# Head outputs of the second attention layer stored dim by dim instead of head by head

## The chip, the cores and the metric

The kernel runs on one core of one Trainium2 chip. The metric is the device time of one execution in microseconds; a time given for a kernel is the median of its runs.

## What is computed

The reference is a small audio tower of two transformer layers over 64 clips of 25 tokens (1600 tokens of 192 numbers). The part that matters here is the attention of the second layer. After the softmax its output of every head is weighted by a "log probability" that compares the twelve heads with each other:

```
product  = einsum('bhij,bhjd->bhid', softmax(q k^T * 64**-0.5), v)   # 12 heads of 64 dims
mean     = product.mean(over heads)
variance = product.var(over heads, ddof=1)
log_probs = -0.5 * (LOG2PI + log(variance) - 0.5 * (product - mean)**2 / variance)
log_probs = log_probs.sum(over d) - log(sqrt(variance)).sum(over d)   # one number per token and head
out = (log_probs * product) in heads, then @ w_out + b_out
```

For one token there are thus 12 x 64 = 768 numbers. Mean and variance are sums over the 12 heads for each of the 64 dims; the factor `log_probs` is a sum over the 64 dims for each of the 12 heads.

## The kernel before

The kernel is written with explicit engines and semaphores. Tokens are cut into 13 tiles (`NT`) of 125 rows (`ROWS`, five clips of 25 tokens), tokens on the partitions. After a front end (spectrum, embedding, first attention scores, about 110 us) comes one software pipeline of 13 tiles, up to about 505 us, and last the mixture of experts (28 slots of 128 tokens). The change lies in the pipeline alone.

In the pipeline every engine runs its own fixed list of stages per step (the call `pipeline(engine, [(stage, lag), ...], NT)`); at step s a stage with lag k works on tile s - k. The order of work on an engine is the order of this list, and engines wait for each other only through semaphores. VectorE's list is silu (lag 2), variance (5), quantise_y (2), gate_heads (5), router_max (6), row_max (3), add_attn0 (1), quantise (1), hidden_scales (1), router_prob (6), product (4), add_ffn_norm (2), mean_heads (4), add_attn1_norm (5).

The 768 numbers of a token lie in two tiles of `heads_mem`, `prod` and `dev`, both float32 and, before the change, head by head: element (h, d) at 64 h + d. Their way for one tile is:

- TensorE, `pv1` (L610): probabilities times values into two PSUM banks, 64 dims and a row sum for each head; after it, on the same engine, `project1` (L600) of the tile before and `v1` (L628, L632) of the next. `v1` writes the same banks and so waits for `prod`.
- VectorE, `product`: L1252 takes the reciprocals of the row sums, L1254 multiplies and writes `prod`.
- VectorE, `mean_heads`: L1262 sums the 12 heads for each dim (64 results), L1264 scales by 1/12.
- GpSimd, `deviation` (L1453): `dev` = `prod` - mean. ScalarE, `dev_square` (L931): squares it in place.
- VectorE, `variance`: L1269 sums the 12 heads for each dim, L1272 takes reciprocals.
- GpSimd, `scale_squares` (L1459): `dev` times these reciprocals.
- VectorE, `gate_heads`: L1278 sums the 64 dims of each head (12 results), L1282 makes the factor, L1284 multiplies `prod` by it in place.
- TensorE, `gated_turn` (L569): transposes `prod` in six blocks of 128 columns; ScalarE copies them to `outT`; `project1` (L600) multiplies block c by block c of the weight `wo1`.

Between these stand others that the prediction names: on VectorE L1213 and L1215 (quantise_y), L1192 and L1195 (silu), L1240 (row_max), L1306 (add_attn1_norm); on GpSimd L1416, a power of one or two numbers per row for the normalisations.

Of the kernel before, what the change touches and what calls it, by code (L numbers as in the profile page):

```python
# [20 lines left out]
SEQ, DIM = 25, 192  # L21
TOKENS = CLIPS * SEQ
ROWS = 5 * SEQ
# [4 lines left out]
HEADS = 12  # L28
D0 = DIM // HEADS
D1 = 64  # L30
INNER = HEADS * D1
# [106 lines left out]
def build(nc, frames, consts, melT, dct, w_proj, w_qkv0, w_in, g_in, w_out0, g_out,  # L138
          w_qkv1, w_out1, b_out, ln_w, w_router, experts, out, rows_dram):
    ctx = ExitStack()  # L140
    with ctx:
        def sb(name, shape, dt=F32):
            return ctx.enter_context(nc.sbuf_tensor(name, shape, dt))
# [23 lines left out]
        h = h_mem[0:ROWS, :].rearrange("p (t n) -> p t n", t=NT)  # L167
# [90 lines left out]
        prod = heads_mem[0:ROWS, 0:INNER]  # L258
        dev = heads_mem[0:ROWS, INNER:2 * INNER]
        mean64 = sb("mean64", [ROWS, D1])  # L260
        var64 = sb("var64", [ROWS, D1])
        ivar64 = sb("ivar64", [ROWS, D1])
        logv = sb("logv", [ROWS, D1])
        stats6 = sb("stats6", [ROWS, 6])
        rowmax, nmax, rsum, factor = (sb(n, [ROWS, HEADS]) for n in ("rowmax", "nmax", "rsum", "factor"))
# [63 lines left out]
        def chain(eng, name, t=0, steps=0, first=0, own=None):  # L329


            n = [first]
            chains.append((name, n, first + own if own else steps))

            def link(ins):
                n[0] += 1
                ins.then_inc(sem(name), 1)
                eng.wait_ge(sem(name), t * steps + n[0] if steps else n[0])
            return link
# [650 lines left out]
        def _(v):  # L990
# [11 lines left out]
            link = chain(v, "w_step")  # L1002
# [243 lines left out]
            def product(t):  # L1246

                link = chain(v, "heads_step", t, 2, own=1)
                v.wait_ge(sem("pv1_mm"), t + 1)
                pv = bank1234[0:ROWS, 2:4, 0:390].rearrange("p b (h d) -> p b h d", d=D1 + 1)  # L1250
                rs = rsum[:, :].rearrange("p (b h) -> p b h", b=2)
                link(v.reciprocal(rs.unsqueeze(3), pv[:, :, :, D1:D1 + 1]))  # L1252
                at_least(v, sem("gated_turned"), t)
                v.tensor_tensor(prod.rearrange("p (b h d) -> p b h d", b=2, h=6), pv[:, :, :, 0:D1],  # L1254
                                rs.unsqueeze(3).to_broadcast([ROWS, 2, 6, D1]), ALU.mult)\
                    .then_inc(sem("prod"), 1)

            def mean_heads(t):
                link = chain(v, "heads_step", t, 2, first=1, own=1)
                v.wait_ge(sem("prod"), t + 1)  # L1260
                at_least(v, sem("dev"), t)
                link(v.tensor_reduce(mean64[:, :], prod.rearrange("p (h d) -> p d h", h=HEADS),  # L1262
                                     AX.X, ALU.add))
                v.tensor_scalar(mean64[:, :], mean64[:, :], 1.0 / HEADS, None, ALU.mult)\  # L1264
                    .then_inc(sem("mean"), 1)

            def variance(t):
                v.wait_ge(sem("sq"), t + 1)
                v.tensor_reduce(var64[:, :], dev.rearrange("p (h d) -> p d h", h=HEADS),  # L1269
                                AX.X, ALU.add).then_inc(sem("var64"), 1)  # L1270
                v.wait_ge(sem("var64"), t + 1)
                v.reciprocal(ivar64[:, :], var64[:, :]).then_inc(sem("ivar"), 1)  # L1272

            def gate_heads(t):

                link = chain(v, "gate_step", t, 2)
                v.wait_ge(sem("scaled"), t + 1)
                link(v.tensor_reduce(factor[:, :], dev.rearrange("p (h d) -> p h d", h=HEADS),  # L1278
                                     AX.X, ALU.add))
                v.wait_ge(sem("logvar"), t + 1)  # L1280

                link(v.tensor_scalar(factor[:, :], factor[:, :], 0.25 * (HEADS - 1),  # L1282
                                     small[0:ROWS, 40:41], ALU.mult, ALU.subtract))
                v.tensor_tensor(prod.rearrange("p (h d) -> p h d", h=HEADS),  # L1284
                                prod.rearrange("p (h d) -> p h d", h=HEADS),
                                factor[:, :].unsqueeze(2).to_broadcast([ROWS, HEADS, D1]),
                                ALU.mult).then_inc(sem("gated"), 1)

            def add_attn1_norm(t):
# [120 lines left out]
        @block.gpsimd  # L1410
        def _(g):
            def powers(name, a, n=1):

                def stage(t):
                    g.wait_ge(sem(name + "_var"), t + 1)
                    g.tensor_tensor(small[0:ROWS, a + n:a + 2 * n], small[0:ROWS, a:a + n],  # L1416
                                    C("minus_half", ROWS)[:, 0:n], ALU.pow)\
                        .then_inc(sem(name + "_rsqrt"), 1)
                return stage

            g.memset(w_all, 0.0).then_inc(sem("filled"), 1)
            g.memset(logmel, 1.0).then_inc(sem("filled"), 1)
            g.wait_ge(sem("in_const"), 16)
            g.wait_ge(sem("var0"), 1)
            g.tensor_tensor(rstd0[:, :], var0[:, :],
                            C("minus_half", ROWS)[:, 0:1].to_broadcast([ROWS, NT]), ALU.pow)\
                .then_inc(sem("rstd0"), 1)


            g.memset(row[:, :], 0.0).then_inc(sem("filled"), 1)  # L1430
            g.wait_ge(sem("abs0_mm"), 1)
            g.memset(vx[:, :, D1:D1 + 1], 1.0).then_inc(sem("filled"), 1)

            prod3 = prod.rearrange("p (h d) -> p h d", h=HEADS)
            dev3 = dev.rearrange("p (h d) -> p h d", h=HEADS)

            def add_bias(t):

                g.wait_ge(sem("x2"), t + 1)
                at_least(g, sem("x2_turned"), t)  # L1440
                g.tensor_tensor(x2[:, DIM:256], x2[:, 128:DIM], C("ones", ROWS)[:, 0:64], ALU.mult)\
                    .then_inc(sem("x2_dup"), 1)
                g.tensor_tensor(tile_of(h, t), tile_of(h, t), boutb[:, :], ALU.add)\
                    .then_inc(sem("h2_biased"), 1)

            def residual(t):
                g.wait_ge(sem("x3"), t + 1)
                g.tensor_tensor(h3, tile_of(h, t), h3, ALU.add).then_inc(sem("residual"), 1)

            def deviation(t):  # L1450

                g.wait_ge(sem("mean"), t + 1)
                g.tensor_tensor(dev3, prod3, mean64[:, :].unsqueeze(1).to_broadcast([ROWS, HEADS, D1]),  # L1453
                                ALU.subtract).then_inc(sem("dev"), 1)

            def scale_squares(t):

                g.wait_ge(sem("ivar"), t + 1)
                g.tensor_tensor(dev3, dev3, ivar64[:, :].unsqueeze(1).to_broadcast([ROWS, HEADS, D1]),  # L1459
                                ALU.mult).then_inc(sem("scaled"), 1)  # L1460

            pipeline(g, [(powers("y", 28), 2), (scale_squares, 5), (powers("quant", 26), 1),
                          (powers("x2", 30), 2), (add_bias, 2), (deviation, 4),
                          (powers("h3", 32, 2), 5), (residual, 5)], NT)


            g.wait_ge(sem("onehot"), 2)
            for p in range(4):
                g.memset(slot_rows[p], 0.0).then_inc(sem("filled"), 1)
            g.wait_ge(sem("filled"), 8)  # L1470
            g.wait_ge(sem("slots"), 1)
            g.wait_ge(sem("row_stored"), 16 * NT)

            def gather(s):
                if s >= 4:
                    g.wait_ge(sem("y_slots"), s - 3)
                g.indirect_dma_start(slot_rows[s % 4], None, rows_dram,  # L1477
                                     bass.IndirectOffsetOnAxis(ap=slot_i[:, s:s + 1], axis=0),
                                     bounds_check=TOKENS - 1, oob_is_err=False)\
                    .then_inc(sem(f"rows_in{s % 4}"), 16)  # L1480

            for s in range(4):
                gather(s)
            for s in range(NS):
                if s + 4 < NS:
                    gather(s + 4)
                g.wait_ge(sem("y_slots"), s + 1)
                g.indirect_dma_start(out_rows, bass.IndirectOffsetOnAxis(ap=slot_i[:, s:s + 1], axis=0),  # L1488
                                     y_out[s % 2], None,
                                     bounds_check=TOKENS - 1, oob_is_err=False)\  # L1490
                    .then_inc(sem(f"y_stored{s % 2}"), 16)
            for p in range(2):
                g.wait_ge(sem(f"y_stored{p}"), 8 * NS)
# [60 lines left out]
```

## Time and profile before

| | us |
|---|---|
| median of 3 runs | 669.82 |
| the runs | 669.46, 669.82, 672.21 |
| the profiled execution, its own time | 671.33 |
| span of the profiled execution, first to last instruction | 669.5 |
| VectorE busy | 396.7 (59% of the span) |
| TensorE busy | 485.1 (72%) |
| GpSimd busy | 168.8 (25%) |

The busy shares are averages over the three parts of the program. In the pipeline VectorE is the fullest engine, in the experts TensorE. The profile's "chain of work that ended last" is followed back from the last instruction: at each step to what released it, or to the instruction before it on its engine. A shorter instruction on this chain shortens the program until something else is late.

### The profile page before, as it was taken

To read this page: it belongs to the slowest core of one execution; us is meant where nothing else is said; L and a number is where in the kernel's file an instruction comes from. 1 tells how busy PE (TensorE), PEld (TensorE's weight loads), DVE (VectorE), ACT (ScalarE), POOL (GpSimd) and SP (SyncE) were. 2 spreads that over 40 slices of the span, in tenths; PEclk is the share of its full clock that TensorE was granted. 3 is DMA by queue.
4 is the path that set the end of the run, shared out by engine and by line. 5 is a ranking of instruction groups with operands and counts; after the bars stand their busy time and mean duration, and the time that the engine had idled before them with its cause. 6 is when DMAs were issued, how large, how long until landed. Compare 5 with 4: busy or idle time off the path is not lost.

```text
span 669.5 us, 11420 instructions
## 1 busy us (share of the span) xinstructions
PE 485.1 (72%) x3655; PEld 393.0 (59%) x3656; DVE 396.7 (59%) x948; ACT 305.9 (46%) x690; POOL 168.8 (25%) x186
## 2 busy tenths in 40 slices
PE   5943332276789878778898878877641499999994
PEld 1423221154577666666766756656531488999994
DVE  3378995455786898898878987764336311111110
ACT  2555653235464456466455655634010243434440
POOL 1010000011223233233143242132111233444441
PEclk9985555577988999999799999997555699999998
DMA  8300000000000000000000000076624522200000
GB/s 221 127 2 0 0 0 0 0 1 1 1 1 0 15 1 15 13 0 13 13 0 13 0 13 15 1 297 261 248 96 154 197 60 60 58 15 0 0 1 0
DMA packets 8043, 32.11 MB, mean 48 GB/s; under 512 B 2747, under 2 KB 5361, under 8 KB 6766
## 3 DMA queue, kind: packets, MB, share of 16 engines
q1 hardware_dynamic: 4878, 27.62, 11.8%
q0 software_dynamic: 3136, 4.13, 2.3%
q8 instruction: 15, 0.25, 0.2%
q14 instruction: 14, 0.11, 0.1%
HBM read 31.14 MB, written 5.68 MB: 55 GB/s over the span
## 4 chain that ended last, share of the span: by engine, by line
PE 36%; DVE 33%; issue 12%; POOL 7%; ACT 6%; DMA 4%; DVEq 1%; ACTq 0%; SPq 0%; POOLq 0%
PE bank L759 8%; PE bank L743 5%; POOL small L1416 3%; PE bank L748 3%; DVE var L1269 3%; PE bank L456 3%; PE bank L610 2%; DVE big L1213 2%; DVE rowmax L1240 2%; DMA w_mem<-rows_dram,slot_i 2%; POOL heads_mem L1453 2%; ACT big L776 2%; PE bank L600 2%; DVE factor L1278 2%; DVE mean L1262 2%
## 5 line engine op out<-in xcount | busy, mean ns | idle before, releaser
L776 ACT ACTIVATE big<-bank 125x500 f32<-125x500 f32 (+10 forms) x223 | 104.9, 514 | 190.3 <-PE bank L632 40.9
L1416 POOL TENSOR_TENSOR small<-small,cst 125x1 f32<-125x1 f32 (+1 forms) x52 | 38.2, 736 | 219.6 <-DVE small L1167 92.8
L1403 DVE SCALAR_TENSOR_TENSOR w_mem<-bank,w_mem 128x192 f32<-128x192 f32 x28 | 11.7, 418 | 105.1 <-PE bank L759 105.1
L759 PE MATMUL bank<-big,w_mem 128*128 x336 | 61.8, 334 | 0.0
L982 ACT ACTIVATE w_mem<-bank 128x384 f32<-128x384 f32 x56 | 24.4, 488 | 74.1 <-PE bank L748 73.9
L759 PEld LDWEIGHTS bank<-big,w_mem 128*128 128x128 f32 x336 | 53.9, 190 | 3.3
L1477 POOL DMA_INDIRECT w_mem<-rows_dram,slot_i x28 | 28.9, 1031 | 76.9 <-DVE w_mem L1403 64.8
L610 PE MATMUL bank<-big 125*125 125x65 f32 x312 | 45.8, 315 | 2.8 <-ACT big L776 2.8
L610 PEld LDWEIGHTS bank<-big 125*125 125x125 f32 x312 | 44.2, 230 | 3.9 <-issue 3.5
L949 ACT ACTIVATE big<-bank,nmax 125x125 f32<-125x125 f32 x156 | 41.4, 397 | 9.3 <-DVE nmax L1243 9.1
L535 PE MATMUL bank<-big,w_mem 128*128 128x125 f32 x312 | 39.9, 286 | 6.6 <-ACT big L776 6.6
L743 PE MATMUL bank<-w_mem,h_mem 128*128 128x128 f32 x336 | 43.4, 280 | 0.1
L535 PEld LDWEIGHTS bank<-big,w_mem 128*128 128x128 f32 x312 | 37.4, 199 | 9.8 <-ACT big L776 9.8
L776 ACT ACTIVATE h_mem<-big 128x1152 f32 x28 | 32.6, 1164 | 19.5 <-issue 19.1
L743 PEld LDWEIGHTS bank<-w_mem,h_mem 128*128 128x128 f32 x336 | 40.8, 196 | 0.6 <-issue 0.5
L600 PE MATMUL bank<-wo,big 128*125 128x192 f32 x156 | 37.4, 403 | 0.9 <-ACT big L776 0.9
L600 PEld LDWEIGHTS bank<-wo,big 128*125 128x125 f32 x156 | 33.7, 241 | 1.3 <-ACT big L776 1.3
L1488 POOL DMA_INDIRECT out<-w_mem,slot_i x28 | 28.3, 1012 | 17.5 <-DVE w_mem L1403 10.2
L1453 POOL TENSOR_TENSOR heads_mem<-heads_mem,mean 125x768 f32<-125x768 f32 x13 | 23.6, 1812 | 33.1 <-DVE mean L1264 33.1
L569 PE MATMUL bank<-cst,heads_mem 125*128 125x125 f32 x78 | 12.5, 302 | 24.9 <-DVE heads_mem L1284 24.9
L1459 POOL TENSOR_TENSOR heads_mem<-heads_mem,ivar 125x768 f32<-125x768 f32 x13 | 23.5, 1806 | 22.5 <-DVE ivar L1272 22.5
L628 PE MATMUL bank<-w_mem,big 128*125 128x384 f32 x52 | 22.2, 553 | 6.4 <-DVE heads_mem L1254 6.4
(258 smaller groups left out, 999.5 us busy)
## 6 DMA issues: line engine op xcount, KB each, us to landing
big<-in_experts SPq DMA_DIRECT2D x8, 2304.0 KB, 10.1
rows_dram<-row SPq DMA_DIRECT2D x13, 219.7 KB
w_mem<-in_w_qkv SPq DMA_DIRECT2D x1, 1728.0 KB, 13.6
big<-in_w_in SPq DMA_DIRECT2D x1, 768.0 KB, 8.7
big<-in_frames SPq DMA_DIRECT2D x4, 156.2 KB
cst<-in_consts SPq DMA_DIRECT2D x1, 597.5 KB, 4.8
wo<-in_w_out SPq DMA_DIRECT2D x1, 576.0 KB, 13.9
w_mem<-rows_dram,slot_i POOLq DMA_INDIRECT x28, 2.2
```

What stands on the lines that cost most here:

```text
L535: pe.matmul(at(j), w1[:, j * 128:(j + 1) * 128], x2T[:, 0, :], start=(j % 4 == 0), stop=False)
L600: mm = pe.matmul(bank[2][0:ROWS, 0:DIM], outT[:, c * ROWS:(c + 1) * ROWS], wo1[:, c, :], start=(c == 0), stop=(c == 5))
L610: mm = pe.matmul(bank[3 + head // 6][0:ROWS, (head % 6) * 65:(head % 6 + 1) * 65], probsT[:, n * ROWS:(n + 1) * ROWS], vx[:, head, :], sta ...
L743: pe.matmul(h_at(f), held[p % 2][:, f * 128:(f + 1) * 128], xT[:, 0:SLOTS], start=(f < 2), stop=False)
L759: mm = pe.matmul(bank[5 + p % 2][:, 0:DIM], hidT[p % 2][:, at * SLOTS:(at + 1) * SLOTS], big[:, bass.ds(own + (FF + REST + f * DIM), DIM)] ...
L776: return act.activation(out_, in_, ACT.Copy)
L949: ins = act.activation(probs[:, n * ROWS:(n + 1) * ROWS], bank[5 + n // 4][0:ROWS, (n % 4) * ROWS:(n % 4 + 1) * ROWS], ACT.Exp, bias=nmax[ ...
L982: act.activation(hidT[p % 2][:, half * 384:(half + 1) * 384], bank[1 + 2 * (p % 2) + half][:, 0:384], ACT.Relu)\
L1416: g.tensor_tensor(small[0:ROWS, a + n:a + 2 * n], small[0:ROWS, a:a + n], C("minus_half", ROWS)[:, 0:n], ALU.pow)\
L1453: g.tensor_tensor(dev3, prod3, mean64[:, :].unsqueeze(1).to_broadcast([ROWS, HEADS, D1]), ALU.subtract).then_inc(sem("dev"), 1)
L1477: g.indirect_dma_start(slot_rows[s % 4], None, rows_dram, bass.IndirectOffsetOnAxis(ap=slot_i[:, s:s + 1], axis=0), bounds_check=TOKENS - ...
L1488: g.indirect_dma_start(out_rows, bass.IndirectOffsetOnAxis(ap=slot_i[:, s:s + 1], axis=0), y_out[s % 2], None, bounds_check=TOKENS - 1, oo ...
```

## The change

`prod` and `dev` are stored dim by dim: element (h, d) at 12 d + h in place of 64 h + d. Every operation reads and writes the same numbers as before; only addresses differ, and the rows of the output projection's weight are permuted on the host, outside the measured time, so that block c of `wo1` matches the new block c of columns. Each engine has the same instructions in the same order as before. What differs per instruction:

| line | before | after |
|---|---|---|
| L1254 product, writes `prod` | consecutive | a step of 12 elements (48 bytes) |
| L1262 mean, L1269 variance, read over 12 heads | a step of 64 elements (256 bytes) | consecutive |
| L1278 factor, reads over 64 dims | consecutive | a step of 12 elements (48 bytes) |
| L1284 gate, in place on `prod` | consecutive, factor repeated 64 times in a row | consecutive, the 12 factors in a row, 64 times |
| L1453, L1459 on GpSimd | consecutive, the 64 numbers of mean or reciprocal in a row, 12 times | consecutive, each number repeated 12 times in a row |

```diff
-                v.tensor_tensor(prod.rearrange("p (b h d) -> p b h d", b=2, h=6), pv[:, :, :, 0:D1],
+                v.tensor_tensor(prod.rearrange("p (d b h) -> p b h d", b=2, h=6), pv[:, :, :, 0:D1],
                                 rs.unsqueeze(3).to_broadcast([ROWS, 2, 6, D1]), ALU.mult)\
...
-                link(v.tensor_reduce(mean64[:, :], prod.rearrange("p (h d) -> p d h", h=HEADS),
+                link(v.tensor_reduce(mean64[:, :], prod.rearrange("p (d h) -> p d h", h=HEADS),
                                      AX.X, ALU.add))
...
-                v.tensor_reduce(var64[:, :], dev.rearrange("p (h d) -> p d h", h=HEADS),
+                v.tensor_reduce(var64[:, :], dev.rearrange("p (d h) -> p d h", h=HEADS),
...
-                link(v.tensor_reduce(factor[:, :], dev.rearrange("p (h d) -> p h d", h=HEADS),
+                link(v.tensor_reduce(factor[:, :], dev.rearrange("p (d h) -> p h d", h=HEADS),
...
-                v.tensor_tensor(prod.rearrange("p (h d) -> p h d", h=HEADS),
-                                prod.rearrange("p (h d) -> p h d", h=HEADS),
-                                factor[:, :].unsqueeze(2).to_broadcast([ROWS, HEADS, D1]),
+                v.tensor_tensor(prod.rearrange("p (d h) -> p d h", h=HEADS),
+                                prod.rearrange("p (d h) -> p d h", h=HEADS),
+                                factor[:, :].unsqueeze(1).to_broadcast([ROWS, D1, HEADS]),
...
-            prod3 = prod.rearrange("p (h d) -> p h d", h=HEADS)
-            dev3 = dev.rearrange("p (h d) -> p h d", h=HEADS)
+            prod3 = prod.rearrange("p (d h) -> p d h", h=HEADS)
+            dev3 = dev.rearrange("p (d h) -> p d h", h=HEADS)
...
-                g.tensor_tensor(dev3, prod3, mean64[:, :].unsqueeze(1).to_broadcast([ROWS, HEADS, D1]),
+                g.tensor_tensor(dev3, prod3, mean64[:, :].unsqueeze(2).to_broadcast([ROWS, D1, HEADS]),
...
-                g.tensor_tensor(dev3, dev3, ivar64[:, :].unsqueeze(1).to_broadcast([ROWS, HEADS, D1]),
+                g.tensor_tensor(dev3, dev3, ivar64[:, :].unsqueeze(2).to_broadcast([ROWS, D1, HEADS]),
...
-    give("in_w_out1", chunks(i["L1_attn_w_out"], 128))
+    by_dim = i["L1_attn_w_out"].reshape(HEADS, D1, DIM).transpose(1, 0, 2).reshape(INNER, DIM)
+    give("in_w_out1", chunks(by_dim, 128))
```

## Rows read from the trace of the kernel before

**Rows 1.** The page: shares of the chain that ended last, by engine.

```profile
PE 36%; DVE 33%; issue 12%; POOL 7%; ACT 6%; DMA 4%; DVEq 1%; ACTq 0%; SPq 0%; POOLq 0%
```

**Rows 2.** VectorE's groups by line: out<-in, shapes, count | busy us, mean ns | idle before.

```profile
L1269 DVE TENSOR_REDUCE var<-heads_mem 125x64 f32<-125x768 f32 x13 | 19.2, 1480 | 3.8 <-ACT heads_mem L931 3.8
L1262 DVE TENSOR_REDUCE mean<-heads_mem 125x64 f32<-125x768 f32 x13 | 19.1, 1470 | 0.1
...
L1284 DVE TENSOR_TENSOR heads_mem<-heads_mem,factor 125x768 f32<-125x768 f32 x13 | 12.5, 958 | 0.5
L1254 DVE TENSOR_TENSOR heads_mem<-bank,rsum 125x768 f32<-125x768 f32 x13 | 12.4, 957 | 0.4
L1278 DVE TENSOR_REDUCE factor<-heads_mem 125x12 f32<-125x768 f32 x13 | 12.4, 953 | 6.1 <-POOL heads_mem L1459 5.7
...
L1042 DVE TENSOR_REDUCE big<-big 125x36 f32<-125x576 f32 x13 | 9.8, 753 | 3.0 <-ACT big L776 3.0
```

**Rows 3.** The chain in order of time, two steps: start us, us, what.

```profile
292.41 1.41 DVE var L1269
...
294.92 1.67 DVE big L1213
...
309.70 1.49 DVE mean L1262
...
311.49 1.81 POOL heads_mem L1453
...
317.87 1.41 DVE var L1269
...
346.05 1.41 DVE var L1269
```

**Rows 4.** The chain again: first and last pieces of each kind.

```profile
177.40 0.97 DVE heads_mem L1254
...
188.09 1.41 DVE var L1269
...
258.78 1.49 DVE mean L1262
...
425.34 11.70 issue
...
437.95 1.48 DVE mean L1262
...
488.20 1.46 DVE var L1269
```

**Rows 5.** Timeline, a step at the lower clock: start us, us, engine, line.

```profile
202.10 4.15 PE L600 MATMUL bank<-wo,big 128*125 128x192 f32 x12
...
202.61 0.96 DVE L1254 TENSOR_TENSOR heads_mem<-bank,rsum 125x768 f32<-125x768 f32 x1
```

**Rows 6.** Line L1213 by itself: duration ns min/median/max, first and last start.

```profile
L1213 DVE TENSOR_SCALAR big<-big,small x13: 487/1658/1662, 125.8 to 424.0; 125x512 f32<-125x512 f32 x13
```

**Rows 7.** Timeline: GpSimd's `scale_squares`, and VectorE and ScalarE around silu.

```profile
294.48 1.81 POOL L1459 TENSOR_TENSOR heads_mem<-heads_mem,ivar 125x768 f32<-125x768 f32 x1 [1.43 <-DVE ivar L1272]
...
313.73 0.63 ACT L892 ACTIVATE big<-big 125x512 f32<-125x512 f32 x1
...
315.66 0.70 DVE L1195 TENSOR_TENSOR big<-big 125x512 f32<-125x512 f32 x1
```

**Rows 8.** GpSimd's groups by line, columns as in rows 2.

```profile
L1453 POOL TENSOR_TENSOR heads_mem<-heads_mem,mean 125x768 f32<-125x768 f32 x13 | 23.6, 1812 | 33.1 <-DVE mean L1264 33.1
...
L1441 POOL TENSOR_TENSOR w_mem<-w_mem,cst 125x64 f32<-125x64 f32 x13 | 4.8, 373 | 7.0 <-DVE w_mem L1232 7.0
L1443 POOL TENSOR_TENSOR h_mem<-h_mem,boutb 125x192 f32 x7 | 4.1, 591 | 0.0
```

**Rows 9.** Stretches of 5 us: busy us of each engine, granted TensorE clock, DMA.

```profile
300.00:305.00 5.00, 5.00 (x51) 4.95 (x49) 4.36 (x12) 3.92 (x15) 0.65 (x1) 1.00 0.00 0
...
330.00:335.00 5.00, 5.00 (x20) 5.00 (x21) 3.66 (x14) 0.85 (x5) 0.18 (x1) 0.50 0.15 45
```

## The prediction

> **What bounds the kernel now.** First the chain of work that ended last, by engine [rows 1]: TensorE 36%, VectorE 33%. Taken in order of time it shows where each rules: TensorE in the front end and the experts, which the change does not touch, VectorE in the pipeline. There a plain step takes 25.46 us (one variance to the next, 292.41 to 317.87) [rows 3], and nearly all of it is VectorE's list in its own order, with two calls to GpSimd between: after the mean (`deviation`) and after the variance (`scale_squares`). So whatever the change takes off these lines comes off the step, unless it is off the chain at that tile. I therefore counted, for each changed line, at how many of 13 tiles the chain passes through it.
>
> - Variance, L1269: all 13, from 188.09 to 488.20 [rows 4]. Behind it the reciprocal, then GpSimd; L1213, which follows on VectorE, takes 487 ns at its shortest but 1658 at the median [rows 6]: it starts 0.44 us after `scale_squares` (294.92 against 294.48) and ends 0.30 us after it [rows 3, 7]. So the GpSimd operation sets VectorE's time here.
> - Factor, L1278: stands right behind this on VectorE, nothing hides it: 13.
> - Mean, L1262: 7, from 258.78 to 437.95 [rows 4]. At the others (the first three, one in the middle, the last two) the path runs through TensorE or ScalarE meanwhile.
> - Product, L1254: 9. Seven stand in the chain by name, from 177.40 on; two more lie in stretches that the chain calls "issue", in which GpSimd waits for VectorE, such as the 11.70 us from 425.34 [rows 4]. At the other four TensorE is busy with L600 beside it: product starts at 202.61, L600 runs from 202.10 for 4.15 us [rows 5], and `v1`, which needs the product, is queued behind that.
>
> **The change part by part.** The key comparison is between three reduces of the same 768 numbers [rows 2]: over 256-byte steps 1470 ns (mean) and 1480 (variance), over consecutive numbers 953 (factor). That it is the step and not the 64 results: the reduce L1042 makes 36 results from 576 consecutive numbers in 753 ns, and (953 - 753) / (768 - 576) = 1.04 ns a number, so both lie on one line, with 153 ns left over, whatever the number of results.
>
> - Mean becomes consecutive: 1470 to 953, -517 ns, 7 times on the chain: -3.62 us. Next is `deviation` (1.81 us from 311.49) [rows 3], which simply starts earlier.
> - Variance becomes consecutive: 1480 to 953, -527 ns, 13 times: -6.85 us.
> - Factor becomes strided, 48 bytes in place of 256. No row has this step. Bounds: nothing, if a short step is free; or a second pass of time for each number, 768 x 1.04 = 0.80 us. I take the surcharge of the other two reduces, (517 + 527) / 2 = 522 ns, the nearest row in operation, engine and count: +522 x 13 = +6.79 us.
> - Product writes with the 48-byte step. No row shows a strided write. Bounds as for the factor, 0 and 0.80 us. Below nothing I exclude: L1254 at 957 ns already lies at the pace of the consecutive reduce (953) [rows 2]. I take 522 ns again, since a number that goes to another place for each step is what slowed the reads: +522 x 9 = +4.70 us. This is the weakest term of the sum.
> - Gate, L1284: consecutive in both; only the order in which the factor is repeated differs. 958 ns with one factor repeated 64 times, the same as L1254 with the row sums repeated likewise [rows 2]; I cost it at nothing.
> - `deviation` and `scale_squares`: 768 numbers in order as before, the second operand repeated 12 times in place of run through 12 times. Taken at nothing; see the second rival.
> - ScalarE's square, the transposes, `outT` and the projection read whole consecutive stretches before and after; the host permutes the weight. Nothing.
>
> On the reads the Trainium skill agrees with the rows: its page Advanced Engine Details and Errata, section SBUF Cachelines, says that accesses which go to a new 16-byte line each time pay a penalty, and that two hits on a line are needed to hide the latency. It speaks of accesses, so by it the product's write would pay as the factor's read does, which speaks against the change; by it the sum is the one below, while with a free write it would be the first rival. The trace shows it for reads alone (953 against 1470 and 1480 ns) and for no write.
>
> Sum: -3.62 - 6.85 + 6.79 + 4.70 = **+1.02 us**. Against the profiled execution's own 671.33 us that is 672.35; the median of the runs lies 1.51 lower, so 669.82 + 1.02 = **670.8 us**. Two strided operations become consecutive and two others strided; what is left is that the mean saves at 7 tiles and the product pays at 9.
>
> What is late next: with product 0.52 later and mean 0.52 shorter, silu starts where it did after the product, while TensorE's way (`v1`, then the first layer's FFN, then ScalarE's sigmoid) starts 0.52 later. It has 1.30 us to spare: ScalarE's L892 ends at 314.36, VectorE's L1195 starts at 315.66 [rows 7]. So it stays hidden.
>
> **Rivals.**
>
> *The write is free, the strided read is not.* Then the product stays at 957 ns: -3.62 - 6.85 + 6.79 = -3.68, **666.1 us**. [...] Against it: nothing in the trace shows it.
>
> *GpSimd pays for each row of its pattern* (the slow side). Its operations on 64 and 192 numbers take 373 and 591 ns [rows 8], 1.70 ns a number; carried to 768 that is 591 + 576 x 1.70 = 1570, while `deviation` takes 1812. If the 242 ns left are for its 12 rows of 64, a row costs 20 ns, and 64 rows of 12 add 52 x 20 = 1.04 us to each operation. `deviation` is on the chain 7 times, `scale_squares` 13 times (through L1213 too): +20.8, with the rest **691.6 us**. It decides from 0.12 us an operation: then 20 x 0.12 + 1.02 passes 3.35 us, 0.5% of the time, about what a measurement of this kernel can tell from no change. Against it: the surplus may as well be a slower pace on longer operations. The Trainium skill speaks for that: GPSIMD Engine Reference, section Elementwise, side-by-side cycle accounting, has 4497 ns for a flat addition of 2048 numbers; estimated from it and the 591 ns, 768 flat numbers take 1803, which leaves nothing for rows and the time at 670.8. No run here has a flat operation of that length.
>
> *A 48-byte step costs nothing*, read or written: -3.62 - 6.85 = -10.47, **659.4 us**. Against: 48 bytes are still 12 numbers away.
>
> *A 48-byte step costs more*, 0.80 us at both: -10.47 + 13 x 0.80 + 9 x 0.80 = +7.13, **677.0 us**. Runs of 64 steps instead of 12 speak for a little of it.
>
> *The reduces do not get faster*, because 12 numbers a result are slow in whatever place; then the factor does not get slower either: +4.70, **674.5 us**. L1042's place on the line speaks against it.
>
> **The clock** can move any of these. In the plain steps TensorE's granted clock is 1.00 (2.4 GHz), but in two places it falls to 0.50 (1.2 GHz), as from 330 to 335 against 300 to 305 [rows 9], and that step takes 28.18 us (317.87 to 346.05) in place of 25.46 [rows 3]: 2.72 us. The two steps look alike until the clock falls, so one such place more or less is possible either way.
>
> **How the numbers follow.** The forecast 52%; free write 23%; free step 6%; dearer step 8%; GpSimd rows 7%; unchanged reduces 2%; others 2%. The range takes in the forecast with a clock place either way (668.1 to 673.5), the free write with part of one (down to 664.5), and above it the unchanged reduces and a little of a dearer step (up to 675.5); free step, most of the dearer step, and GpSimd rows are left out. Faster by over 0.5%: somewhat over half of the free write (its 3.68 lies just past 3.35), 13, the free step 6, the forecast with one clock place less 4: 23%. Slower: dearer step 8, GpSimd 7, unchanged reduces 2, the forecast with one place more 8: 25%. Within: 52%.
>
> **What would show it.** In the changed kernel's groups: L1262 and L1269 at about 953 ns, L1278 at about 1475, L1254 at about 1480 (957 if the write is free), L1284 at 958, L1453 and L1459 near 1812 (2850 for the second rival). In the chain: the variance at every tile, the mean at about half. The prediction is wrong if the write is free, if the 48-byte step has another price than the 256-byte one, if GpSimd's operations change, or if the number of steps at the lower clock does.

## The result and the profile after

| | before | after |
|---|---|---|
| median of 20 runs, us | 673.08 | 668.89 |
| lowest and highest, us | 669.46 to 677.18 | 666.27 to 673.31 |
| span of the profiled execution, us | 669.5 | 666.1 |

The ratio is 0.994 with a 95% interval of 0.9917 to 0.9964: the changed kernel is 0.6% faster, 4.2 us by the medians. The forecast was +1.0 us. (Here and below a ratio leaves out runs that were marked as slow, so it need not be the quotient of two medians.)

The groups by line of the changed kernel, VectorE first, with the columns of [rows 2]; then L1213 by itself, as in [rows 6]:

```profile
L1278 DVE TENSOR_REDUCE factor<-heads_mem 125x12 f32<-125x768 f32 x13 | 19.5, 1499 | 5.2 <-POOL heads_mem L1459 4.8
L1254 DVE TENSOR_TENSOR heads_mem<-bank,rsum 125x768 f32<-125x768 f32 x13 | 19.4, 1491 | 0.4
L1213 DVE TENSOR_SCALAR big<-big,small 125x512 f32<-125x512 f32 x13 | 15.0, 1154 | 0.5
L1284 DVE TENSOR_TENSOR heads_mem<-heads_mem,factor 125x768 f32<-125x768 f32 x13 | 12.5, 958 | 0.5
L1262 DVE TENSOR_REDUCE mean<-heads_mem 125x64 f32<-125x768 f32 x13 | 12.3, 947 | 0.1
L1269 DVE TENSOR_REDUCE var<-heads_mem 125x64 f32<-125x768 f32 x13 | 12.3, 946 | 3.8 <-ACT heads_mem L931 3.8
...
L1459 POOL TENSOR_TENSOR heads_mem<-heads_mem,ivar 125x768 f32<-125x768 f32 x13 | 19.6, 1504 | 15.5 <-DVE ivar L1272 15.5
L1453 POOL TENSOR_TENSOR heads_mem<-heads_mem,mean 125x768 f32<-125x768 f32 x13 | 19.5, 1504 | 27.6 <-DVE mean L1264 26.6
...
L1213 DVE TENSOR_SCALAR big<-big,small x13: 488/1352/1356, 126.3 to 422.2; 125x512 f32<-125x512 f32 x13
```

Set beside [rows 2] and [rows 8], VectorE did what was forecast: two reduces went from 1470 and 1480 to 947 and 946 ns, the factor's reduce from 953 to 1499, the product from 957 to 1491. What was not forecast is in the two rows of GpSimd: its operations fell from about 1810 to 1504 ns each. L1213, held on VectorE until `scale_squares` ends, fell with them: its median is 1352 ns, where [rows 6] had 1658.

The best measure is one step of the pipeline, from one variance to the next, since it does not depend on how often TensorE's clock falls. Stretches of the changed kernel cut at the starts of L1269 (length; busy time and count of TensorE, its weight loads, VectorE, ScalarE, GpSimd; granted clock; DMA):

```profile
240.00:266.35 26.35, 23.48 (x172) 19.76 (x172) 21.86 (x57) 14.25 (x40) 7.59 (x9) 0.87 0.03 10
266.35:291.29 24.94, 20.69 (x174) 16.67 (x174) 21.71 (x56) 14.78 (x41) 7.60 (x9) 1.00 0.03 9
291.29:317.59 26.30, 23.38 (x172) 19.62 (x172) 21.81 (x56) 14.00 (x39) 7.59 (x9) 0.87 0.03 9
317.59:342.53 24.94, 20.69 (x174) 16.66 (x174) 21.71 (x56) 14.78 (x41) 7.60 (x9) 1.00 0.03 9
```

At clock 1.00 a step takes 24.94 us; before it took 25.46 [rows 3]. A step in which the clock falls takes 26.3, where the one in [rows 3] took 28.18; four such steps stand in this execution, two in that of before. I call the steps at clock 1.00 plain steps below.

### The profile page after: what moved, and what is told of

Its sections match the earlier page's. It is cut to its first block, busy times and chain, and to the rows that moved or that the text cites. A ratio compares the mean times of both kernels' runs of the same rounds, so it can differ in the third digit from the quotient of the medians.

```text
span 666.1 us, 11420 instructions
## 1 busy us (share of the span) xinstructions
PE 489.6 (74%) x3655; PEld 396.4 (60%) x3656; DVE 391.7 (59%) x948; ACT 303.9 (46%) x690; POOL 161.2 (24%) x186
## 4 chain that ended last, share of the span: by engine, by line
PE 39%; DVE 30%; issue 13%; ACT 7%; POOL 5%; DMA 4%; DVEq 1%; ACTq 0%; POOLq 0%; SPq 0%
PE bank L759 8%; PE bank L743 5%; PE bank L610 4%; PE bank L748 3%; POOL small L1416 3%; DVE factor L1278 3%; PE bank L456 3%; PE bank L600 2%; DMA w_mem<-rows_dram,slot_i 2%; ACT big L776 2%; DVE big L1213 2%; DVE var L1269 2%; PE bank L628 2%; DVE heads_mem L1284 1%; DMA rows_dram<-row 1%
## 5 line engine op out<-in xcount | busy, mean ns | idle before, releaser
L1416 POOL TENSOR_TENSOR small<-small,cst 125x1 f32<-125x1 f32 (+1 forms) x52 | 38.1, 733 | 236.6 <-DVE small L1167 97.9
L610 PE MATMUL bank<-big 125*125 125x65 f32 x312 | 48.2, 327 | 2.8 <-ACT big L776 2.8
L610 PEld LDWEIGHTS bank<-big 125*125 125x125 f32 x312 | 46.5, 240 | 4.0 <-issue 3.5
L600 PE MATMUL bank<-wo,big 128*125 128x192 f32 x156 | 36.0, 393 | 0.9 <-ACT big L776 0.9
L748 PE MATMUL bank<-w_mem,h_mem 64*128 64x128 f32 x336 | 26.4, 289 | 0.0
L1453 POOL TENSOR_TENSOR heads_mem<-heads_mem,mean 125x768 f32<-125x768 f32 x13 | 19.5, 1504 | 27.6 <-DVE mean L1264 26.6
```

The lines of the kernel that those rows point to most:

```text
L600: mm = pe.matmul(bank[2][0:ROWS, 0:DIM], outT[:, c * ROWS:(c + 1) * ROWS], wo1[:, c, :], start=(c == 0), stop=(c == 5))
L610: mm = pe.matmul(bank[3 + head // 6][0:ROWS, (head % 6) * 65:(head % 6 + 1) * 65], probsT[:, n * ROWS:(n + 1) * ROWS], vx[:, head, :], sta ...
L748: mm = pe.matmul(h_at(f), held[p % 2][r:r + 64, FF + (f // 2) * 128:FF + (f // 2 + 1) * 128], xT[r:r + 64, SLOTS:2 * SLOTS], start=False, ...
```

## The experiments

In the extracts below, `dev "(h d) -> p h d"` is short for `dev.rearrange("p (h d) -> p h d", h=HEADS)`, and `...` marks what is left out.

**GpSimd's second operand.** Before, each operation ran through 64 numbers 12 times; after, it takes each number 12 times in a row. Two kernels exchange just this: e1 gives the changed kernel the old manner, e2 gives the kernel before the new one.

```diff
 e1, in the changed kernel:
+  g.tensor_tensor(dev "(h d) -> p h d", prod "(h d) -> p h d", mean64[:, :].unsqueeze(1).to_broadcast([ROWS, HEADS, D1]), ...
+  g.tensor_tensor(dev3, dev3, ivar64[:, 0:HEADS].unsqueeze(1).to_broadcast([ROWS, D1, HEADS]), ...
 e2, in the kernel before:
+  g.tensor_tensor(dev "(d h) -> p d h", prod "(d h) -> p d h", mean64[:, :].unsqueeze(2).to_broadcast([ROWS, D1, HEADS]), ...
+  g.tensor_tensor(dev "(d h) -> p d h", dev "(d h) -> p d h", ivar64[:, :].unsqueeze(2).to_broadcast([ROWS, D1, HEADS]), ...
```

> The changed kernel, but GpSimd's second operand is run through instead of repeated, on the same consecutive 768 numbers: deviation takes the 64 means in a row, 12 times (the instruction of before), scale_squares takes 12 reciprocals in a row, 64 times. The values of mean and reciprocal thus meet the wrong heads and dims. Theory (a second operand that is repeated in a row is what made GpSimd faster, and GpSimd is the whole gain): L1453 and L1459 both back at about 1810 ns, L1213 back at about 1660, VectorE's four lines as in the changed kernel; time 668.9 + 13 x 0.31 + 7 x 0.1 = 673.6 us, equal to before. Rival 1 (rows of 12 are what is cheap, repeated or not): L1453 at 1810, L1459 stays at 1504, time about 669 to 670. Rival 2 (the gain lies elsewhere, as in the clock): whatever the two lines take, the time stays near 668.9.

> The kernel before, with head-by-head storage, but GpSimd's two operations take the second operand as the changed kernel does: each number 12 times in a row, over the same consecutive 768 numbers (values meet the wrong heads and dims). Theory (GpSimd is the whole gain): L1453 and L1459 at 1504 ns, L1213 at 1360, L1262 and L1269 still at 1475, L1254 and L1278 at 955; time 673.1 - 4.0 - 0.7 to 2.1 = 667 to 668.4 us, so as fast as the changed kernel or a little faster. Rival (VectorE's lines or the clock make the gain): time stays near 673.

The two lines by themselves in e1 (duration ns min/median/max, first and last start), then one of its plain steps:

```profile
L1453 POOL TENSOR_TENSOR heads_mem<-heads_mem,mean x13: 1801/1805/1816, 186.9 to 492.7; 125x768 f32<-125x768 f32 x13
L1459 POOL TENSOR_TENSOR heads_mem<-heads_mem,ivar x13: 1799/1805/1815, 197.1 to 499.0; 125x768 f32<-125x768 f32 x13
...
274.14:299.48 25.34, 20.51 (x173) 16.51 (x174) 22.12 (x56) 14.53 (x40) 8.17 (x9) 1.00 0.03 9
```

The same of e2:

```profile
L1453 POOL TENSOR_TENSOR heads_mem<-heads_mem,mean x13: 1500/1504/1506, 183.4 to 476.2; 125x768 f32<-125x768 f32 x13
L1459 POOL TENSOR_TENSOR heads_mem<-heads_mem,ivar x13: 1500/1502/1503, 192.4 to 483.6; 125x768 f32<-125x768 f32 x13
...
264.11:289.13 25.02, 20.52 (x173) 16.52 (x174) 21.79 (x56) 14.68 (x40) 7.59 (x9) 1.00 0.03 9
```

In e1 both lines are back at 1805 ns, with 12 rows of 64 and with 64 rows of 12 alike: the length of a row does not matter, the repetition does. The plain step is 25.34 to 25.36 us, 0.1 below the kernel before. So in a plain step VectorE's four changed lines together are worth -0.1 us (forecast: 0), and GpSimd the other 0.42. e2 says the same from the other side: GpSimd alone takes the plain step from 25.46 to 25.02.

The whole times differ by more than the plain steps. e2 is at 666.86 us, a ratio of 0.994 (0.990 to 0.997): no slower than the changed kernel, without its change of layout. e1 is at 677.8 us, 1.009 (1.005 to 1.013), above the 673.6 expected. Against the median of before taken beside them, 673.78, e2 is 6.9 us faster and e1 4.0 us slower. The profiled executions differ in their steps at the lower clock as well: three in e1, of 28.1 to 28.3 us, two in the kernel before, of 28.2, and in e2 one of 26.4 and one of 25.4. Whether the operand or the layout brings these about is not shown.

**What a flat second operand costs.** e12 multiplies by 768 different numbers instead of 64 repeated ones.

```diff
-  g.tensor_tensor(dev3, dev3, ivar64[:, :].unsqueeze(2).to_broadcast([ROWS, D1, HEADS]),
+  g.tensor_tensor(dev, dev, prod,
```

> The changed kernel, but scale_squares multiplies by the 768 numbers of prod in place of the 64 reciprocals: a second operand with no repetition of any kind (the factor comes out different). Tells what the changed kernel's repetition saves. Theory (a repeated number need not be read again; otherwise each number of the second operand costs): L1459 at about 1805 ns, as with the 64 numbers run through 12 times. Rival (going back to the start of the 64 numbers costs, reading on does not): L1459 at about 1504 ns.

```profile
L1459 POOL TENSOR_TENSOR heads_mem<-heads_mem x13: 1800/1808/1812, 192.9 to 493.9; 125x768 f32<-125x768 f32 x13
```

1808 ns at the median, as with 64 numbers run through 12 times. Going back to the start of the 64 costs nothing, and reading on costs; a number repeated in a row saves (1808 - 1504) / 768 = 0.40 ns an element. The time of this kernel, 675.73 us, is a single run.

**Which of the two operations carries the gain.** e7 gives only `scale_squares` the old manner.

```diff
-  g.tensor_tensor(dev3, dev3, ivar64[:, :].unsqueeze(2).to_broadcast([ROWS, D1, HEADS]),
+  g.tensor_tensor(dev "(h d) -> p h d", dev "(h d) -> p h d", ivar64[:, :].unsqueeze(1).to_broadcast([ROWS, HEADS, D1]),
```

> The changed kernel, but scale_squares alone runs its second operand through (64 numbers, 12 times; reciprocals meet the wrong dims), deviation repeats it as in the changed kernel. Tells which of GpSimd's two operations carries the gain. Theory (scale_squares in full, through L1213; deviation only by the 0.1 us until VectorE itself is late): L1459 at 1805, L1453 at 1504 ns, step at the higher clock 24.94 + 0.30 = 25.24 us. Rival (both alike): 24.94 + 0.21 = 25.15 us.

```profile
320.82:346.05 25.23, 20.52 (x173) 16.53 (x174) 22.01 (x57) 14.45 (x40) 7.89 (x9) 1.00 0.03 9
```

L1459 is back at 1806 ns at the median, L1453 stays at 1502. The plain steps take 25.23 to 25.25 us, as the theory had it: `scale_squares` is worth 0.30 us a step, all that it got shorter, and `deviation` the other 0.12 (25.36 less 25.24). The chain of the changed kernel shows why `deviation` gives so little:

```profile
285.14 0.37 DVE row L1294
...
286.57 0.17 DVE small L1302
...
286.80 1.00 POOL small L1416
```

`deviation` ran from 285.13 for 1.50 us, to 286.63, and GpSimd's next, L1416, now waits for VectorE's L1302 instead, which ends at 286.74. Past 0.1 us the shorter `deviation` only makes GpSimd wait. (The single run of this kernel took 675.4 us, with two steps of 28.1 and one of 26.7.)

**Strided steps on GpSimd.** e3 (changed layout, GpSimd walking heads outside and dims inside) and e4 (layout before, dims outside and heads inside) stride both its first operand and its result.

```diff
 e3, in the changed kernel:
+  dev3 = dev.rearrange("p (d h) -> p h d", h=HEADS)   # prod3 likewise; mean64, ivar64 .unsqueeze(1)
 e4, in the kernel before:
+  dev3 = dev.rearrange("p (h d) -> p d h", h=HEADS)   # prod3 likewise; mean64, ivar64 .unsqueeze(2)
```

> The changed kernel, values all right, but GpSimd walks heads outside and dims inside: its first operand and its result go in steps of 48 bytes, the second operand runs through 64 numbers 12 times. If the step costs GpSimd nothing: L1453 and L1459 at 1810 ns as before, time about 673.6 us. If it costs as VectorE's reads showed (0.5 us or more an operation): 2300 ns or more, and with 0.8 us more than now on scale_squares 13 times and most of it on deviation 7 times, time 684 us or more.

> The kernel before, values all right, but GpSimd walks dims outside and heads inside: its first operand and its result go in steps of 256 bytes, each number of the second operand is repeated 12 times in a row. If the step costs GpSimd nothing: 1504 ns, time 667 to 668.4 us, the changed kernel's speed without its change of layout. If it costs as VectorE's reads showed: 2000 ns or more, time 676 us or more.

The line L1459 of e3, and of e4:

```profile
L1459 POOL TENSOR_TENSOR heads_mem<-heads_mem,ivar x13: 2182/2190/2220, 193.2 to 506.4; 125x768 f32<-125x768 f32 x13
```

```profile
L1459 POOL TENSOR_TENSOR heads_mem<-heads_mem,ivar x13: 1927/1937/1942, 192.1 to 494.4; 125x768 f32<-125x768 f32 x13
```

The step costs GpSimd too: 2190 against 1805 ns, and 1937 against 1504. That is less than either expectation had for a costly step (2300 and 2000 ns), and e4's time lies between its two forecasts. So the new manner cannot simply be had in the old layout: e4 is at 672.25 us, ratio 1.004 (0.999 to 1.008), e3 at 689.43, 1.030 (1.022 to 1.037). That is what the change of layout is good for: it lets GpSimd repeat a number in a row over consecutive data. The Trainium skill (GPSIMD Engine Reference, section Performance pitfalls for Q7 kernels) names a surcharge of about a half for reads in steps of over 8 bytes; here, with the result strided too, it was a fifth to under a third, and the measurement decides.

**The price of the strided write.** e5 lets the product write consecutively in the changed kernel.

```diff
-  v.tensor_tensor(prod.rearrange("p (d b h) -> p b h d", b=2, h=6), pv[:, :, :, 0:D1],
+  v.tensor_tensor(prod.rearrange("p (b h d) -> p b h d", b=2, h=6), pv[:, :, :, 0:D1],
```

> The changed kernel, but the product writes its 768 numbers consecutively, head by head, while all others take them as dim by dim (heads and dims are mixed up). This gives the price of the strided write alone. Theory (it is paid in full on VectorE at about 9 of 13 tiles): L1254 at 957 ns in place of 1492, a step at the higher clock 24.45 us in place of 24.94, time 668.9 - 9 x 0.53 = 664.1 us. Rival (the write's surcharge is hidden behind TensorE, which waits for the product only through v1): step and time unchanged, 24.94 and 668.9.

```profile
L1254 DVE TENSOR_TENSOR heads_mem<-bank,rsum x13: 957/958/959, 177.7 to 472.5; 125x768 f32<-125x768 f32 x13
...
289.50:313.99 24.49, 20.68 (x174) 16.67 (x174) 21.27 (x56) 14.86 (x41) 7.58 (x9) 1.00 0.03 9
```

L1254 takes 958 ns, the plain step 24.49 us, the time is 662.17 (ratio 0.987, 0.982 to 0.991). The write is paid for on VectorE, 0.45 us of its 0.53 in a plain step, as the theory had it; the rival falls.

**Taking the two strided operations away.** With the costs known, the next three kernels move each strided operation off VectorE, to where a step may cost less. In e9 the matrix products of `pv1` write PSUM dim by dim, so that the product reads runs of 6 numbers and writes consecutively. In e10 `scale_squares` writes its result head by head into a third tile, so that the factor's reduce reads consecutively; the first operand is still read consecutively. e11 has both. (In e10 and e11 two tables of the experts' routing also move into the third tile's memory, to make room for it.)

```diff
 e9:
-  mm = pe.matmul(bank[3 + head // 6][0:ROWS, (head % 6) * 65:(head % 6 + 1) * 65],
+  mm = pe.matmul(bank[3 + head // 6][0:ROWS, 0:390].rearrange("p (d h) -> p h d", h=6)[:, head % 6, :],
...
+  pv = bank1234[0:ROWS, 2:4, 0:390].rearrange("p b (d h) -> p d b h", h=6)
...
+  v.tensor_tensor(prod.rearrange("p (d b h) -> p d b h", b=2, h=6), pv[:, 0:D1, :, :],
+                  rs.unsqueeze(1).to_broadcast([ROWS, D1, 2, 6]), ALU.mult)
 e10:
-  g.tensor_tensor(dev3, dev3, ivar64[:, :].unsqueeze(2)...
+  g.tensor_tensor(by_head[:, :].rearrange("p (h d) -> p d h", h=HEADS), dev3, ivar64[:, :].unsqueeze(2)...
-  link(v.tensor_reduce(factor[:, :], dev.rearrange("p (d h) -> p h d", h=HEADS),
+  link(v.tensor_reduce(factor[:, :], by_head[:, :].rearrange("p (h d) -> p h d", h=HEADS),
```

> The changed kernel, values all right, but the values' product already lands dim by dim in its two PSUM banks (each matrix product writes its 65 columns 6 places, 24 bytes, apart), so that VectorE's L1254 reads runs of 6 numbers and writes consecutively. If TensorE and the PSUM reads do not mind: L1254 at about 960 ns, L610 unchanged, step at the higher clock 24.45, time about 664 us, faster than the changed kernel by 0.7%. If a strided PSUM write slows TensorE as the strided SBUF write slowed VectorE (1.56 times): L610's 24 products take 4.4 in place of 2.8 us, the slack of about 1.3 us before L1252 is used up, and the time is 669 to 673 us.

> The changed kernel, values all right, but scale_squares reads dev dim by dim and writes its result head by head into a third tile, so that the factor's reduce (L1278) reads consecutively; GpSimd gets a result step of 256 bytes instead. From the runs with both the first operand and the result strided on GpSimd (1940 against 1504 ns, 2192 against 1805): if the step costs on the read alone, L1459 stays at 1504, L1278 falls from 1502 to 953, time 668.9 - 13 x 0.55 = 661.8 us. If it costs on the write alone, L1459 goes to 1890 to 1940, and 0.39 to 0.44 of the 0.55 us go back: 667 us.

> The changed kernel, values all right, with both additions that each gave time alone: the values' product lands dim by dim in PSUM (as in e9) and scale_squares writes a third tile head by head (as in e10). Then none of VectorE's five operations on the 768 numbers goes in strided steps. Theory (they lie one behind the other on VectorE and add up): L1254's and L1278's operations at 957 and 953 ns, step at the higher clock 24.40 - 0.46 = 23.94 us, time 656.0 - 5 = 651 us. Rival (TensorE or ScalarE is late next, since their work in a step has not shrunk): step 24.2 to 24.4 us, time 654 to 656 us.

The 24 products of one tile on TensorE, in the changed kernel and in e9:

```profile
275.12 2.80 PE L610 MATMUL bank<-big 125*125 125x65 f32 x24
...
276.32 2.80 PE L610 MATMUL bank<-big 125*125 125x65 f32 x24
```

Of e9, L610 by itself (the changed kernel has 272/273/442 too) and one plain step:

```profile
L610 PE MATMUL bank<-big x312: 272/273/442, 176.6 to 474.3; 125*125 125x65 f32 x156
...
267.58:292.06 24.48, 20.53 (x173) 16.53 (x174) 21.25 (x56) 14.51 (x40) 7.58 (x9) 1.00 0.03 9
```

Of e10, the two lines concerned (two lines were added above them, so L1461 is `scale_squares` and L1280 the factor) and one plain step:

```profile
L1461 POOL TENSOR_TENSOR by_head<-heads_mem,ivar x13: 1510/1522/1537, 192.6 to 476.2; 125x768 f32<-125x768 f32 x13
L1280 DVE TENSOR_REDUCE factor<-by_head x13: 952/953/953, 195.1 to 477.7; 125x12 f32<-125x768 f32 x13
...
263.03:287.43 24.40, 20.51 (x173) 16.52 (x174) 21.17 (x56) 14.45 (x40) 7.61 (x9) 1.00 0.03 9
```

Of e11, one plain step:

```profile
290.29:314.24 23.95, 20.53 (x173) 16.53 (x174) 20.72 (x57) 14.51 (x40) 7.61 (x9) 1.00 0.03 9
```

In e9 L1254 takes 957 ns, and TensorE's products, written 24 bytes apart, are no slower than before. Beside each runs a weight load of 190 ns at the median, so whether a slower write hides there was not tried. GpSimd pays 18 ns, not 400, for a result 256 bytes apart. e4, which walks in the same order and reads 256 bytes apart as well, pays 433: there the read is nearly all of it. For the 48 bytes of e3 no run parts read from write.

| kernel | plain step, us | median, us | ratio to before (95%) |
|---|---|---|---|
| before | 25.46 | 672.64 to 673.72 | |
| the change | 24.94 | 668.89 | 0.994 (0.992 to 0.996) |
| e9 | 24.48 | 663.78 | 0.986 (0.982 to 0.990) |
| e10 | 24.40 | 656.03 | 0.977 (0.973 to 0.981) |
| e11 | 23.95 | 650.36 | 0.965 (0.962 to 0.969) |

In the plain step the savings on VectorE add up, as the theory had it, and nothing else became late. e11 is 3.5% faster than the kernel before by the ratio, and 2.8% below the changed kernel by the medians.

The whole times again say more than the plain steps. e9 came out as expected (664), but e10's 656.03 us is below both of its forecasts (661.8 and 667): its plain step is 0.54 us shorter, about 7 us over 13 tiles, and 12.9 came off. In the profiled executions e10 has one low-clock step, of 25.78 us, where the changed kernel has four. e9 has one of 27.98 and starts its first variance at 194.76 us, e10 at 191.04; from 180 to 195 us the granted clock is 0.50 in e9, while in e10 it is 0.81 up to 190 and then 1.00. Why the clock falls less often in e10 was not tried.

## Why the prediction missed

**The step that failed** is the one on GpSimd: "768 numbers in order as before, the second operand repeated 12 times in place of run through 12 times. Taken at nothing; see the second rival." Each operation got 0.30 us shorter, 1504 ns where 1812 and 1806 had been. I had a rival for a dearer GpSimd, from a price for rows, and bounded the term on that side alone; a gain was not excluded by any row, and should have been the other bound. With `scale_squares` at 13 tiles (by the prediction's own count) 13 x 0.30 = 3.9 us come off, with `deviation` 7 x 0.12 = 0.8: -4.7 in all. The rival itself fell with e1, where 64 rows of 12 took as long as 12 rows of 64, and with e12: 768 flat numbers took 1808 ns, near the 1803 that the prediction had set against it.

**VectorE's terms** held in size:

| line | forecast, ns | measured, ns |
|---|---|---|
| mean L1262 | -517 | -523 |
| variance L1269 | -527 | -534 |
| factor L1278 | +522 | +546 |
| product L1254 | +522 | +534 |

The strided write, which I called the weakest term, costs what a strided read costs; the free-write rival, which would have given a similar time (666.1 us), is wrong in its mechanism, and so is a dearer or a free 48-byte step. In the plain step the product's write counts for 0.45 us (e5), not 0.53: the next instruction on VectorE, L1221, starts 0.14 us before the longer product ends, and 0.08 before the shorter one does.

With the measured sizes the prediction's counts give -7 x 0.523 - 13 x 0.534 + 13 x 0.546 + 9 x 0.534 = +1.3 us for VectorE, and with GpSimd -3.4, near the 4.2 us measured by medians and equal to the difference of the two spans. That the sum comes so close is partly luck. Neither side alone comes out so: e1, which has VectorE's part without GpSimd's, is 4.0 us above the kernel before, not 1.3, and e2, which has GpSimd's part alone, 6.9 below it, not 4.7. In a plain step VectorE's part is -0.1 us (e1). What the two sides do beyond the plain steps stays open.

The time of 668.89 us lies inside the forecast's range, 664.5 to 675.5, for reasons that the forecast did not have: the gain comes from a term that was put at nothing, and the base of the forecast, 669.82, was the median of 3 runs, where 20 runs have 673.08.

**The chain.** That L1213 is held by `scale_squares` was read rightly from [rows 6, 7], and it is why the gain on GpSimd came through on VectorE: e7's 0.30 us a step. Over the runs the median of L1213 follows that of L1459: 1352 ns at 1504, 1657 at 1805 (e1), 1785 at 1937 (e4), 2036 at 2190 (e3). That a shorter mean would simply let `deviation` start earlier was right too. Behind `deviation`, VectorE's own list (L1302) is late next, and beside the mean it is GpSimd's L1443. In a plain step the chain of the changed kernel goes through that to L1294 and no longer through the mean, which stands in the chain at 3 tiles where it stood at 7:

```profile
284.40 0.59 POOL h_mem L1443
...
285.14 0.37 DVE row L1294
```

L1443 ends at 284.99, the scaling behind the mean (L1264) at 285.05, so a mean shorter still would gain little there. TensorE's way stayed hidden, as forecast: ScalarE's L892 ends at 288.62, VectorE's L1195 starts at 289.17.

**The clock.** One low-clock place more or less was in the range. It moved otherwise: the changed kernel's profiled execution has four steps at about 26.3 us where before had two at 28.2. Their surcharge together is alike (4 x 1.4 against 2 x 2.7 us). What decides how many there are, and whether the clock stays at 1.2 GHz for about 7 us (249.0 to 255.8) or for 10 (326.6 to 336.9 before), was not tried. e1's time, higher than its plain steps explain, goes with its three such steps; that they are all of the reason is not shown.

## What to carry to other kernels

When a layout changes, cost every operand of every engine that touches the tile, on both sides of nothing: here the engine that was written off as unchanged made the gain, and the two gains and two losses on the engine that was studied cancelled to within 0.1 us a plain step. Then look for who can stride for free: a producer that is not charged for its writes (here TensorE into PSUM, and GpSimd's results) can hand a busy engine consecutive data at little cost: 18 ns an operation on GpSimd, none that shows on TensorE.

## What was not expected of the hardware

- GpSimd, combining 768 float32 numbers per partition with a second operand (L1453 subtracts, L1459 multiplies): 1805 ns if the operand changes with each element (64 numbers 12 times, 12 numbers 64 times, or 768 different ones), 1504 ns if each number is repeated 12 times in a row.
- On GpSimd a strided first operand and result cost 385 to 433 ns more (48 and 256 bytes), a strided result alone (256 bytes) 18 ns.
- On VectorE a strided write (48 bytes) costs 534 ns over 768 numbers, as much as a strided read (546 with 48 bytes, 523 and 534 with 256).
- Matrix products with 65 columns of float32, 24 bytes apart in PSUM, take as long as consecutive ones (273 ns at the median, beside weight loads of 190), and VectorE reads runs of 6 from two banks at full pace (957 ns). The Trainium skill (PSUM — Partial Sum Buffer, section Specifications (TRN2)) says that non-contiguous patterns slow matrix products significantly; that did not show here, and the measurement decides.
